# Layer 1 attention: two heads on the two halves of the array, maxima pass and weighing pass in one phase, rotation tables made in the first phase

### What is the reference?

```python
q = (x @ Wq + bq).reshape(B, T, H, HD).transpose(0, 2, 1, 3)
k = (x @ Wk + bk).reshape(B, T, H, HD).transpose(0, 2, 1, 3)
v = (x @ Wv + bv).reshape(B, T, H, HD).transpose(0, 2, 1, 3)
q_content, q_spatial = (q[..., :half], q[..., half:])
...
base = jax.nn.sigmoid(nrope_freq[0]) * SDT_L + MIN_L * BASE_FREQUENCY
rng = ARM_ATTENTION * jnp.pi
q_spatial = _nrope(q_spatial.reshape(B * H, T, half), base, rng).reshape(B, H, T, half)
...
score = jnp.einsum('bhqd,bhkd->bhqk', q, k) / jnp.sqrt(jnp.float32(HD))
attn = jax.nn.softmax(score, axis=-1)
out = jnp.einsum('bhqk,bhkd->bhqd', attn, v)
out = out.transpose(0, 2, 1, 3).reshape(B, T, E)
return out @ Wo + bo
```

### What was edited?

The rotation tables are made in the set-up phase, written to DRAM, and read back, with the weights, during the layer norm of layer 1. q and k are used as they are: head 0 on rows 0 to 63, head 1 on rows 64 to 127, two matmuls that contract over 64 rows each. v has no ones any more: the two heads' weighing matmuls have 64 output rows each and write the two halves of one bank, and the sums of the probabilities are added up on VectorE and summed over partitions by one matmul for each set. A set is one batch and one half of the queries. Passes one and two and the output projection are one phase: the maxima of sets 0 and 1 come first (16 pieces for both heads together, 128x1024), then 32 units of pass two, and in the first 16 of them one piece of pass one each, for sets 2 and 3. The core of the diff, with the functions `join`, `turn` and `split` (maxima joined, turned, split and sent) and the semaphores' declarations left out:

```diff
+                sp.dma_start(rope[:], D["l1_weights"][:, r0:L1_WIDTH]).then_inc(rope_in, 16)
...
+                for i, t in enumerate((sin, cos)):
+                    sp.wait_ge(turns_ready, i + 1)
+                    sp.dma_start(D["l1_turns"][i], t[:]).then_inc(turns_out, 16)
+                sp.wait_ge(turns_out, 32)
...
+                act.wait_ge(rope_in, 16)
+                act.activation(f[:, 0:1], rcol("freq"), ACT.Sigmoid).then_inc(base_ready, 1)
...
+                act.wait_ge(angles_ready, 1)
+                act.activation(sin[:], ang[:], ACT.Sin).then_inc(sines_ready, 1)
+                act.wait_ge(half_ready, 1)
+                act.activation(cos[:], half[:], ACT.Sin).then_inc(sines_ready, 1)
...
 def attn_l1(nc, M, D):
 
     H1, DH1 = 2, 64
-    layer_norm(nc, M, M.x, M.h, lambda b: M.mod[:, 1, 1, b:b + 1], lambda b: M.mod[:, 1, 0, b:b + 1])
-    PI = 3.1415925
+    SETS = [(b, half) for b in range(B) for half in range(2)]
+    NS1 = len(SETS)
+    heads = [slice(DH1 * h, DH1 * (h + 1)) for h in range(H1)]
...
-        qz = [sb("q_T_head0", [P, N]), sb("q_T_head1", [P, N])]
-        v = sb("v_and_ones", [P, NBLK, H1, P])
-        onT = sb("o_normed_T", [P, N])
-        ones = sb("ones", [96, P], BF16)
-        mrow = sb("neg_max_rows", [96, B * H1, T], BF16)
...
+        qT = sb("q_T", [P, N])
+        v = sb("v", [P, NBLK, P])
+        ones = sb("ones", [P, P], BF16)
+        layer_norm(nc, M, M.x, M.h, lambda b: M.mod[:, 1, 1, b:b + 1], lambda b: M.mod[:, 1, 0, b:b + 1],
+                   [(W[:], D["l1_weights"]), (sin[:], D["l1_turns"][0]), (cos[:], D["l1_turns"][1])])
...
-                    for blk in range(NBLK):
-                        mm = pe.matmul(M.ps[:, 4 + blk // 4, (blk % 4) * P:(blk % 4 + 1) * P],
-                                       M.h[:, blk * P:(blk + 1) * P], col("wv"), start=True, stop=True)
-                        if blk % 4 == 3:
+                        if what:
+                            for blk in range(4 * c, 4 * c + 4):
+                                mm = pe.matmul(M.ps[:, 4 + c, (blk % 4) * P:(blk % 4 + 1) * P],
+                                               M.h[:, blk * P:(blk + 1) * P], col("wv"), start=True, stop=True)
...
+                        if what:
+                            dve.wait_ge(v_ready, c + 1)
+                            dve.tensor_tensor(v[:, 4 * c:4 * c + 4, :], M.ps[:, 4 + c, :].rearrange("p (k d) -> p k d", k=4),
+                                              col("bv").unsqueeze(1).to_broadcast([P, 4, P]), ALU.add)
...
+                def s1_bank(n):
+                    return 2 * (n % 3) if n < 16 else 0
...
+                    def first(n):
+                        s, r = divmod(n, 8)
+                        i, half = divmod(r, 2)
+                        b, qh = SETS[s]
+                        if n >= 16:
+                            pe.wait_ge(s1_done, n)
+                        elif n >= 3:
+                            pe.wait_ge(s1_done, n - 2)
+                        q0, k0 = b * T + qh * CH + i * P, b * T + half * CH
+                        for h in range(H1):
+                            mm = pe.matmul(M.ps[:, s1_bank(n) + h, :], qT[heads[h], q0:q0 + P], kT[heads[h], k0:k0 + CH],
+                                           start=True, stop=True)
+                        mm.then_inc(s1_ready, 1)
+
...
+                    def second(u):
+                        s, kb = divmod(u, QB)
+                        b, qh = SETS[s]
+                        if kb == 0:
+                            pe.wait_ge(rows_in[s], 48)
+                        if u == 0:
+                            pe.wait_ge(s1_done, 16)
+                        if u >= 2:
+                            pe.wait_ge(exp_done, u - 1)
+                        k0, q0 = b * T + kb * P, b * T + qh * CH
+                        bank = S2_BANK + 2 * (u % 2)
+                        for h in range(H1):
+                            pe.matmul(M.ps[:, bank + h, :], kT[heads[h], k0:k0 + P], qT[heads[h], q0:q0 + CH],
+                                      start=True, stop=False)
+                        for h in range(H1):
+                            mm = pe.matmul(M.ps[:, bank + h, :], ones[DH1 * h:DH1 * h + 3, :],
+                                           mrow[DH1 * h:DH1 * h + 3, s, :], start=False, stop=True)
+                        mm.then_inc(s2_ready, 1)
+
+                    def weigh(u):
+                        s, kb = divmod(u, QB)
+                        b, qh = SETS[s]
+                        pe.wait_ge(exp_done, u + 1)
+                        if kb == 0 and s:
+                            pe.wait_ge(o_copied, s)
+                        for h in range(H1):
+                            mm = pe.matmul(M.ps[heads[h], O_BANK, :], v[:, b * QB + kb, heads[h]], prob[:, u % PROBS, h, :],
+                                           start=kb == 0, stop=kb == QB - 1)
+                        mm.then_inc(pv_done, 1)
+
+                    def total(s):
+                        side_free_for("sum", s)
+                        pe.wait_ge(added, QB * (s + 1))
+                        for h in range(H1):
+                            mm = pe.matmul(M.ps[heads[h], SIDE, :], M.ones[:, 0:DH1], acc[:, s % 2, h, :], start=True,
+                                           stop=True)
+                        mm.then_inc(side_ready, 1)
+
+                    def project(s):
+                        side_free_for("out", s)
+                        pe.wait_ge(normed, s + 1)
+                        pe.matmul(M.ps[:, SIDE, :], col("wo"), onT[:, s % 2, :], start=True, stop=True).then_inc(side_ready, 1)
+
+                    for n in range(16):
+                        first(n)
+                        if n == 10:
+                            turn(0)
+                    for u in range(NS1 * QB):
+                        s, kb = divmod(u, QB)
+                        second(u)
+                        if s + 2 < NS1:
+                            first(16 + u)
+                        if kb == 0 and 1 <= s < NS1 - 1:
+                            turn(s + 1)
+                        if u == 1:
+                            turn(1)
+                        if u:
+                            weigh(u - 1)
+                        if s and kb == 1:
+                            total(s - 1)
+                        if s and kb == 5:
+                            project(s - 1)
+                    weigh(NS1 * QB - 1)
+                    total(NS1 - 1)
+                    project(NS1 - 1)
+
+                @block.scalar
+                def _(act):
+                    def save(s):
+                        act.wait_ge(pv_done, QB * (s + 1))
+                        if s >= 2:
+                            act.wait_ge(normed, s - 1)
+                        act.activation(o_raw[:, s % 2, :], M.ps[:, O_BANK, :], ACT.Copy).then_inc(o_copied, 1)
+
+                    for u in range(NS1 * QB):
+                        s, kb = divmod(u, QB)
+                        act.wait_ge(s2_ready, u + 1)
+                        if u >= PROBS:
+                            act.wait_ge(pv_done, u - PROBS + 1)
+                            act.wait_ge(added, u - PROBS + 1)
+                        bank = S2_BANK + 2 * (u % 2)
+                        act.activation(prob[:, u % PROBS, :, :], M.ps[:, bank:bank + 2, :], ACT.Exp,
+                                       scale=DH1 ** -0.5).then_inc(exp_done, 1)
+                        if s and kb == 0:
+                            save(s - 1)
+                    save(NS1 - 1)
 
                 @block.vector
...
+                    def first(n):
+                        s, r = divmod(n, 8)
+                        i, half = divmod(r, 2)
+                        dve.wait_ge(s1_ready, n + 1)
+                        if r == 0 and s >= 2:
+                            dve.wait_ge(joined, s - 1)
+                        dve.tensor_reduce(mparts[:, s % 2, :, half].rearrange("p (h i) -> p h i", h=H1)[:, :, i],
+                                          M.ps[:, s1_bank(n):s1_bank(n) + 2, :], AX_X, ALU.max).then_inc(s1_done, 1)
+
...
+                    def add(u):
+                        s, kb = divmod(u, QB)
+                        if kb == 0:
+                            return
+                        dve.wait_ge(exp_done, u + 1)
+                        if kb == 1:
+                            if s >= 2:
+                                dve.wait_ge(side_ready, side_at[("sum", s - 2)] + 1)
+                            dve.tensor_tensor(acc[:, s % 2, :, :], prob[:, (u - 1) % PROBS, :, :], prob[:, u % PROBS, :, :],
+                                              ALU.add).then_inc(added, 2)
+                        else:
+                            dve.wait_ge(added, u)
+                            dve.tensor_tensor(acc[:, s % 2, :, :], acc[:, s % 2, :, :], prob[:, u % PROBS, :, :],
+                                              ALU.add).then_inc(added, 1)
+
```

(154 more changed lines are left out.)

131 lines of the change are left out of this document (50 added, 81 removed).

### Where does the old version spend its time?

How to read it: one execution, slowest core, us unless ns; L and a number is a source line. 1 busy time by engine, 2 the same in 40 slices (tenths; PEclk the granted TensorE clock), 3 DMA queues, 4 the chain that set the end, 5 groups by cost and what they waited for, 6 DMA issues and landing times. The chain is left out here.

```text
span 3170.6 us, 38287 instructions
## 1 busy us (share of the span) xinstructions
PE 2570.0 (81%) x12617; PEld 1084.4 (34%) x12617; DVE 1849.6 (58%) x4336; ACT 1405.5 (44%) x2480; POOL 526.8 (17%) x586
## 2 busy tenths in 40 slices
PE   6789989999999998997675898794556784988848
PEld 4323334333334343332332344341122331333225
DVE  2476767767677767673355723347998346666242
ACT  2255555566656566665243032335332431556420
POOL 1200111111101011100064000004795001000000
PEclk8589889999999999998688999887899895899968
DMA  2211211221222112120000000002342012010010
GB/s 66 88 50 53 69 65 66 72 73 50 77 70 74 60 59 73 61 71 19 32 1 6 1 1 24 1 8 90 119 146 99 1 42 84 20 37 25 14 81 14
DMA packets 73448, 163.28 MB, mean 51 GB/s; under 512 B 19770, under 2 KB 35514, under 8 KB 69566
## 3 DMA queue, kind: packets, MB, share of 16 engines
q1 hardware_dynamic: 73252, 160.85, 14.7%
HBM read 125.46 MB, written 34.34 MB: 50 GB/s over the span
## 5 line engine op out<-in xcount | busy, mean ns | idle before, releaser
L1440 ACT ACTIVATE sb_prob<-ps 128x512 f32<-128x512 f32 (+1 forms) x1216 | 650.1, 575 | 459.9 <-PE ps L1251 306.5
L1225 PE MATMUL ps<-sb_k_stack_half,sb_q_stack_half 78*128 78x512 bf16 (+3 forms) x1536 | 483.9, 349 | 61.2 <-DMA sb_q_stack_half<-alibi 34.0
L1251 PE MATMUL ps<-sb_q_stack_half,sb_k_stack_half 81*128 81x512 bf16 (+2 forms) x1792 | 471.8, 320 | 52.4 <-ACT sb_prob L1440 49.8
L1361 DVE TENSOR_REDUCE sb_row_max<-ps 128x1 f32<-128x512 f32 x512 | 346.7, 688 | 157.0 <-PE ps L1225 155.8
L1370 DVE CUSTOM_DVE_ANT_0 sb_masked_scores<-ps,sb_mask_row,sb_row_max 128x128 bf16<-128x128 f32 (+3 forms) x512 | 274.2, 545 | 94.1 <-PE ps L1225 91.1
L1370 DVE CUSTOM_DVE_ANT_0 sb_masked_scores<-ps,sb_mask_row 128x128 bf16<-128x128 f32 (+3 forms) x512 | 228.8, 488 | 155.5 <-PE ps L1225 154.8
L1251 PEld LDWEIGHTS ps<-sb_q_stack_half,sb_k_stack_half 81*128 81x128 bf16 x1792 | 165.1, 101 | 326.1 <-ACT sb_prob L1440 156.8
L1272 PE MATMUL ps<-sb_prob,sb_v_first_half 128*9 128x512 f32 (+3 forms) x2048 | 251.1, 565 | 0.0
L625 DVE CUSTOM_DVE_ANT_0 sb_masked_scores<-ps,sb_mask_row 128x128 f32<-128x128 f32 (+7 forms) x256 | 183.6, 756 | 112.0 <-PE ps L554 111.0
L2554 PE MATMUL ps<-sb_read_out,sb_ident 128*128 128x512 f32 x256 | 139.6, 678 | 119.6 <-DVE sb_read_out L2641 113.6
L1225 PEld LDWEIGHTS ps<-sb_k_stack_half,sb_q_stack_half 78*128 78x128 bf16 x1536 | 152.0, 103 | 231.5 <-DVE sb_row_max L1370 61.3
(11 more groups left out here) (400 smaller groups left out, 4069.9 us busy)
## 6 DMA issues: line engine op xcount, KB each, us to landing
sb_q_stack_half<-q_rows SPq DMA_DIRECT2D x192, 96.0 KB
sb_k_stack_half<-k_rows SPq DMA_DIRECT2D x96, 192.0 KB
o_rows<-sb_o_raw SPq DMA_DIRECT2D x64, 256.0 KB, 4.0
sb_b_spread<-b_rows SPq DMA_DIRECT2D x32, 512.0 KB, 4.9
sb_c_spread<-c_rows SPq DMA_DIRECT2D x32, 512.0 KB, 3.7
sb_k_stack_half<-k_rows SPq DMA_DIRECT2D x96, 96.0 KB
q_rows<-sb_qk_parts SPq DMA_DIRECT2D x48, 128.0 KB, 2.7
k_rows<-sb_qk_parts SPq DMA_DIRECT2D x48, 128.0 KB, 2.2
```

What stands on the lines that cost most here:

```text
L1225: pe.matmul(M.ps[:, k % RING, 0:hi - lo], qst[half][0:S1_ROWS, s, j, at:at + P], kst[half][0:S1_ROWS, s, lo // CH, j, 0:hi - lo], start=Tr ...
L1251: mm = pe.matmul(bank[:, x * w + lo:x * w + hi], kst[half][0:S2_ROWS, s, t // 4, j, t % 4 * P:(t % 4 + 1) * P], qst[half][0:S2_ROWS, s, j, ...
L1361: dve.reduce_max(rowmax[:, tau % 3, 0, at:at + 1], M.ps[:, k % RING, 0:w], AX_X).then_inc(first_done, 1)
L1440: act.activation(prob[:, st % PROB_STEPS, heads[0]:heads[-1] + 1, a:CH], scores.rearrange("p (j q) -> p j q", j=len(heads)), ACT.Exp).then ...
```

### How fast was the old version?

| stage of the profiled execution | us from the span's start | length |
|---|---|---|
| set-up phase; the last operation on the modulation ends at 23.1 | 0 to 23.9 | 23.9 |
| layer norm | 1697.4 to 1713.5 | 16.1 |
| rotation tables | 1713.5 to 1731.4 | 17.9 |
| projections | 1731.4 to 1759.8 | 28.4 |
| pass one; its last maximum is taken at 1818.7 | 1759.8 to 1824.7 | 64.9 |
| pass two | 1824.7 to 1956.9 | 132.2 |
| output projection | 1956.9 to 1965.5 | 8.6 |

### What did the forecast say?

TensorE was taken to bound both passes. The merged phase at 124 us in place of 206 saves 82, tables 18, projections 3, set-up costs 1: 102 us less, 3071 us, range 3050 to 3103.

### Did it help?

Change in run time: -3.2%.

The kernel after takes 3064.12 us (median of 4 runs, 3059.1 to 3082.43), the kernel before 3172.64 (4 runs), so the medians are 108.5 us apart. The estimated ratio, which is not the ratio of the two medians, is 0.9682, with a 95% interval of 0.9646 to 0.9718: 3.2% less, about 101 us (89 to 112). The profiled execution took 3066.68 us, its span is 3064.4 us, 106.2 less than before.

A forecast was written before the change was run, and what follows sets the result against it.

The forecast's parts named there:

- TensorE bounds both passes, and a pair on disjoint halves costs what one did: Both passes before: TensorE idle only 4.2 and 5.5 us ahead of score matmuls; two matmuls together cost one, inferred for rows.
- The size of a unit: Merged phase, TensorE: 0.86 + 0.22 + 0.86 + 0.86 and some 0.3 for tiling changes, 3.1 us with a piece; 2.2 without.
- 16 units with pieces in 53 us: Merged phase: 16 units holding a piece of pass one take 53 us, with a stall or two; VectorE nearly as busy.
- 22 us for the first 16 pieces, 38 for the units without a piece, 11 for the tail: Merged phase: first pieces bound by VectorE, 22 us with start; units without pieces, with sums and projections, 38; tail 11.
- The table phase goes whole, the set-up grows by 1 us, the reading hides behind the layer norm: Rotation tables: 17.9 us less; set-up may end about 1 us later; reading 1.4 MB back hides behind the layer norm.
- The projections save 3 us: Projections of layer 1's attention: about 3 us less.
- The rival price: Merged phase: row halves run serially at full clock, kernel about 3117 us; no chance of its own given.
- The other rival: Merged phase: serial row halves and 1.2 GHz throughout, 151 us of matmuls become some 300, kernel about 3265; slower 0.03.

### Why was the prediction right?

The prediction was 3071 us with a range of 3050 to 3103; measured were 3064.12. Its mechanism came true, two heads at once on the two halves of the array. But the merged phase (both passes and the output projection in one) saved 14.6 us less than forecast, and the unchanged stages behind it, for which nothing was forecast, took 14.7 us less. That these two cancelled is luck; without the second the kernel would have come out at about 3082.

The main cause of the measured outcome is that the two heads' matmuls run at the same time on two halves of the array. With both the score and the weighing matmuls put back on the whole array, one head after the other, and all else left as changed, the merged phase took 201.4 us instead of 138.4. So these halves are worth 62.9 of the 67.4 us by which the passes and the output projection became shorter, and that although the clock worked against them: the kernel after ran its first units at 1.2 GHz, which cost it 2.8 us, while with both put back the clock stayed at 1.00 there. The other 4.4 us are a difference of several things: one phase instead of three, bf16 matmuls in pairs (an estimated 3.9 us less, 64 of 0.22 us against 32 of 0.32), and the sums as work of their own. Put back alone, the scores cost 42.7 us and the weighing 25.4. The second part is the table phase, 17.9 us, which went whole.

In what follows a unit is the work on one block of 128 keys and 512 queries for both heads: scores, a bf16 matmul that subtracts the maxima, and the weighing. A piece is one step of pass one for both heads: scores and their maximum. Point by point:

- TensorE bounds both passes, and a pair on disjoint halves costs what one did. Right but for 0.1 to 0.2 us a pair (next point). It had been seen before for parts split by columns; for parts split by rows it was inferred, and the trace shows it: two float32 scores of 512 columns take 1.06 us by halves, 1.92 one after the other. The Trainium skill, page "TensorE: Matmul & The Clock Gate", section "Part 3: Packing small matmuls — row/col tiling", says that matmuls at different tile positions run concurrently; by that section, the trace agrees, with four instructions busy for 1.13 us where serial ones were busy for 1.98.
- The size of a unit: 3.1 us with a piece of pass one in it, 2.2 without. This is the step that was mis-sized. Measured are 3.45 and 2.39. A pair of halves does not take the 0.86 us of a single matmul, but 1.01 to 1.06, and the bf16 pair 0.32 instead of 0.22; 0.3 us had been set for this in a unit, and it is 0.65.
- 16 units with pieces in 53 us, of which 3.4 were for stalls. They took 61.1 (1758.77 to 1819.87). 16 units of 3.45 us are 55.2, less 1.0 because the first has nothing to weigh yet. The other 7.0 us: TensorE started on them at 0.50 granted clock, 1.2 GHz, after 2.36 us of waiting for the last maxima, and the first two units took 4.41 and 4.49 us instead of 2.44 and 3.66, 2.8 us more. Once it waited 1.75 us for VectorE, which was busy with a reciprocal of 3.35 us between two maxima. The rest is one matmul pair for the sums (0.96), an output projection (1.06) and two turnings of maxima (0.21 each).
- 22 us for the first 16 pieces, 38 for the units without a piece, 11 for the tail. Measured: 23.1, 44.0 and 10.1. In the 44.0 are 38.2 for 16 units of 2.39 us, where 35.2 had been set; the rest are sums, projections and the last weighing. VectorE did bound the first 16 pieces, all but the first few, which met a clock of 0.50: it took a maximum over 1024 every 1.15 us. The forecast had taken its 1.23 us for an addition from a row that is a multiplication, and the additions measured 1.22. In all the merged phase was to take 124 us and took 138.4: 67.4 saved in place of 82.
- The table phase goes whole, the set-up grows by 1 us, the reading hides behind the layer norm. Right: 17.9 us gone, 0.3 more in the set-up, where the last table is ready at 16.1 us while TensorE works to 21.2, and a layer norm of 16.1 us, as without, though it reads 95 GB/s over it, some 1.5 MB.
- The projections save 3 us. They saved 5.6. With the tables alone moved they saved 1.5. With the scores on the whole array, and so four more additions to write q for each head, they took 25.4 us instead of 22.8, so the one addition for both heads' q is worth 2.6. For the last 1.5 us there is no run; what else changed is that v is added in four pieces instead of 16 and that its matmuls come between those of q and k.
- Nothing was forecast for the stages behind. They became 14.7 us shorter, with the same instructions. By luck this made up for the 14.6 us missing in the merged phase. The sum of the changed parts alone, 90.5 us less, would have put the kernel at about 3082, inside the range too.
- The rival price, row halves one after the other at full clock, 3117 us, was near: with the scores over the whole array the kernel took 3109.46 us, weighing by halves kept. The other rival, a clock of 1.2 GHz through the whole phase, did not come: 0.97 was granted over the 32 units, with 0.50 at their start alone.

Of the 14.7 us, 11.4 lie in two stretches, the layer norm with routing of layer 1's experts (47.5 to 42.7 us) and the layer norm ahead of layer 2 (22.2 to 15.6 us), in which the granted clock was 0.63 and 0.60 before, 0.70 and 0.98 after. A second trace of the kernel before repeated its own two lengths within 0.1 us (47.4 and 22.1); of the kernel after there is one trace. With the tables alone moved they were 47.0 and 20.9, with all maxima first 42.5 and 21.2 us. That they follow where in time the attention ends, and so where the clock falls and rises, is argued from this and was not isolated. The remaining 3.3 us are within what other stages move between two executions of one kernel (7.4 us in one layer norm with routing). Such moves can be as large as the whole gain: with the tables alone moved the time behind the stage was 1191.4 us, almost that of the kernel after, yet the two stretches gave only 1.8 us of it. There the last stage took 145.2 us; the kernel before took 151.8 in one execution and 145.7 in the other. So how much of the 14.7 us belongs to the change is open.

### What carries over to other kernels?

Where a matmul contracts over zeros or makes rows that only repeat a sum, put two independent problems on the halves of the array: price the pair at one matmul plus about 0.1 us for each of its instructions (a float32 matmul shows as two, a bf16 one as one), not at one matmul bare. Here that gave 1.06 us for scores, 1.01 for weighing and 0.32 for bf16. Then look at the next engine, for the pair asks twice as much of it at a time: here VectorE, with 2.45 us in a unit of 3.45, had room, and a single reciprocal of 3.35 us in its queue was enough for a stall. Interleaving two phases whose work is already bound by one engine brought some 3 us of 206. And a gain of 90 us in the changed stages can show as more than 100, because unchanged stages behind them can meet another clock or differ from execution to execution. So read the changed stage's own length: it was 268.1 us in both traces of the kernel before, whose spans were 12 us apart.

### What did the runs show of the hardware?

- The two halves start almost together (two instructions of 0.59 us each are busy 0.60 us in all), and the second instruction of the float32 pair later than at full width. In the kernel after, a score pair starts at 1839.02 us and its second pair of instructions at 1839.55, 0.53 us later; over the whole array the next instruction starts after 0.43 us, with weight loads of the same 0.19 us. View: timeline of PE, from 1839.8 to 1839.9 us:

```profile
1839.55 0.60 PE L2246 MATMUL ps<-sb_q_T,sb_k_T 64*128 64x512 f32 x2
```

- Where the shape of the part in use changes, about 0.1 us more passes: two float32 matmuls over the whole array took 1.72 us between others of their shape, 1.81 to 1.82 with halves on one side of them, and 1.91 to 1.92 with halves on both. The Trainium skill, page "TensorEngine Tiling (Array Packing)", section "Tiling Modes", Key Properties, says that changing the tiling mode drains TensorE; this case's times agree with that, at about 0.1 us for a change. That a drain is what passes in it, no row here shows.
- TensorE's clock fell in a phase in which it was busy most of the time. In the kernel after, it was granted 0.50 (1.2 GHz) from 1758.77 to at least 1764.5 us, behind a stretch in which it was busy 19.43 of 23.13 us with a wait of 1.32 us for VectorE and one of 2.36 us at its end, and 0.99 over the 25 us after. With the scores over the whole array it was busy 29.30 of 30.70 us in the same part, with a single wait for VectorE of 1.41 us at its end; there 1.00 was granted over the next 80 us. View: busy time in stretches, first two of the kernel after, then of the one with whole-array scores:

```profile
1758.77:1764.50 5.73, 5.73 (x14) 1.78 (x14) 1.12 (x2) 1.02 (x1) 0.00 (x0) 0.50 0.00 0
1764.50:1790.00 25.50, 25.50 (x105) 6.71 (x105) 16.77 (x20) 7.33 (x8) 0.00 (x0) 0.99 0.00 1
1735.30:1766.00 30.70, 29.30 (x65) 12.71 (x66) 20.88 (x23) 1.24 (x1) 0.00 (x0) 0.95 0.00 1
1766.00:1846.00 80.00, 79.98 (x218) 26.09 (x219) 38.79 (x42) 15.96 (x16) 0.00 (x0) 1.00 0.00 1
```
